# Expert units that add into the output rows themselves, in place of a combine stage at the end

## The edit

Routing writes x after attention straight into the output rows in HBM, and the tokens' weights, in order of token and choice, into a small array in HBM (wflat). In each unit GpSimd issues four more gathers behind the next unit's weights, for each row tile the 128 weights of its rows (4 bytes each) and the 128 output rows as they stand. They wait for the scatter of the unit before to have landed. VectorE, in place of ScalarE, makes `weight * result + old row` from PSUM, and the scatter goes to the output rows. Slots without a token have an index out of bounds and are skipped. The zeroing of yrows during attention and the combine stage are gone.

```diff
...
-                    sp.dma_start(yrows[0:B * S * 2].rearrange("(p g r) d -> g p (r d)", p=P, g=4 * NQ)[ds(q * 4, 4)]
-                                 .rearrange("g p x -> p g x"), zeros[:].unsqueeze(1).to_broadcast([P, 4, ZC])).then_inc(y_zeroed, 16)
...
-                    sp.dma_start(x1rows[b], X[:, b]).then_inc(x1_out, 16)
+                    sp.dma_start(out[b], X[:, b]).then_inc(x1_out, 16)
...
+                sp.wait_ge(weighed, 1)
+                sp.dma_start(wflat.rearrange("(b p j k) o -> p b (j k o)", b=B, p=P, j=J),
+                             by_row.rearrange("p (b j) k -> p b (j k)", b=B)).then_inc(weights_out, 16)
...
-                then(v.tensor_tensor(W[:], W[:], valid[:], ALU.mult))
+                v.tensor_tensor(by_row.rearrange("p c k -> p k c"), W[:], valid[:], ALU.mult).then_inc(weighed, 1)
...
+                then(v.tensor_scalar(used[:], used[:], -float(OUTSIDE), float(OUTSIDE), ALU.mult, ALU.add))
+                then(v.tensor_tensor(tabd[:], tabr[:], used[:], ALU.add))
+                then(v.tensor_copy(dest[:, 0:TILES], tabd[:]))
                 then(v.scalar_tensor_tensor(out=tabd[:], in0=tabr[:], scalar=2.0, in1=second[:], op0=ALU.mult, op1=ALU.add))
-                then(v.tensor_tensor(tabd[:], tabd[:], spare[:], ALU.subtract))
-                then(v.tensor_tensor(tabd[:], tabd[:], used[:], ALU.mult))
-                then(v.tensor_tensor(tabd[:], tabd[:], spare[:], ALU.add))
-                then(v.tensor_copy(dest[:, 0:TILES], tabd[:]))
-
-
-def build_experts(nc, c, wi_gate, wi_up, wo, xrows, yrows):
-
-
-
-
-
-    ident, rowof, dest, wrow = c["ident"], c["rowof"], c["dest"], c["wrow"]
+                then(v.tensor_tensor(tabd[:], tabd[:], used[:], ALU.add))
+                then(v.tensor_copy(wsel[:, 0:TILES], tabd[:]))
...
+                def gather_old(n):
+                    if n >= 2:
+                        pool.wait_ge(y_put, (n - 1) * UT).then_inc(passed, 1)
+                    if n >= 1:
+                        pool.wait_ge(y_out[(n - 1) % 2], 16 * UT * ((n + 1) // 2)).then_inc(passed, 1)
+                    for t in range(UT):
+                        at = n * UT + t
+                        nc.gpsimd.indirect_dma_start(
+                            out=w_slot[:, n % 2, t, 0:1], out_offset=None, in_=wflat,
+                            in_offset=bass.IndirectOffsetOnAxis(ap=wsel[:, at:at + 1].bitcast(U32), axis=0),
+                            bounds_check=2 * B * S - 1, oob_is_err=False).then_inc(old_in[n % 2], 16)
+                        nc.gpsimd.indirect_dma_start(
+                            out=old[:, n % 2, t], out_offset=None, in_=outrows,
+                            in_offset=bass.IndirectOffsetOnAxis(ap=dest[:, at:at + 1].bitcast(U32), axis=0),
+                            bounds_check=B * S - 1, oob_is_err=False).then_inc(old_in[n % 2], 16)
+
                 def scatter(n):
                     pool.wait_ge(y_put, (n + 1) * UT).then_inc(passed, 1)
                     for t in range(UT):
+                        at = n * UT + t
                         nc.gpsimd.indirect_dma_start(
-                            out=yrows, in_=ysb[:, n % 2, t], in_offset=None,
-                            out_offset=bass.IndirectOffsetOnAxis(ap=dest[:, n * UT + t:n * UT + t + 1].bitcast(U32), axis=0),
-                        ).then_inc(y_out[n % 2], 16)
+                            out=outrows, in_=ysb[:, n % 2, t], in_offset=None,
+                            out_offset=bass.IndirectOffsetOnAxis(ap=dest[:, at:at + 1].bitcast(U32), axis=0),
+                            bounds_check=B * S - 1, oob_is_err=False).then_inc(y_out[n % 2], 16)
+                nc.gpsimd.memset(w_slot[:], 0.0).then_inc(w_cleared, 1)
+                nc.gpsimd.memset(old[:], 0.0).then_inc(w_cleared, 1)
+                pool.wait_ge(w_cleared, 2).then_inc(passed, 1)
...
                     if n + 2 < UNITS:
                         gather_x(n + 2)
                         gather_w(n + 2)
+                    gather_old(n)
                 scatter(UNITS - 1)
...
-                def put(n, t):
-                    act.wait_ge(y_ready, n * UT + t + 1)
-                    at_least(act, y_out[n % 2], (n // 2) * 16 * UT)
-                    nc.scalar.copy(ysb[:, n % 2, t], yp[:, t, 0:D]).then_inc(y_put, 1)
...
-                    for v, j in after[:len(after) // 2]:
+                    for v, j in after:
                         split_hi(v, j)
-                    put(n, 0)
-                    for v, j in after[len(after) // 2:]:
-                        split_hi(v, j)
-                    put(n, 1)
...
+                def put(n, t):
+                    dve.wait_ge(y_ready, n * UT + t + 1)
+                    if t == 0:
+                        dve.wait_ge(old_in[n % 2], (n // 2 + 1) * 32 * UT)
+                        at_least(dve, y_out[n % 2], (n // 2) * 16 * UT)
+                    nc.vector.scalar_tensor_tensor(out=ysb[:, n % 2, t], in0=yp[:, t, 0:D], scalar=w_slot[:, n % 2, t, 0:1],
+                                                   in1=old[:, n % 2, t], op0=ALU.mult, op1=ALU.add).then_inc(y_put, 1)
...
+                    for v, j in after[:len(after) // 2]:
                         split_lo(v, j)
+                    put(n, 0)
+                    for v, j in after[len(after) // 2:]:
+                        split_lo(v, j)
+                    put(n, 1)
...
-def build_combine(nc, c, x1rows, yrows, out):
-
-    W = c["W"]
-    with ExitStack() as ctx:
-        def sb(n, s, t): return ctx.enter_context(nc.sbuf_tensor(n, s, t))
-        def sem(n): return ctx.enter_context(nc.semaphore(n))
-        GC = 4
-        NGR = C64 // GC
-        X = sb("x_again", [P, NGR, GC, D], F32)
-        Y = sb("y_again", [P, NGR, GC, 2, D], F32)
-        y = yrows[0:B * S * 2].rearrange("(p g r) d -> g p (r d)", p=P, g=NGR)
-        rows_in = [sem(f"c_rows_in{g}") for g in range(NGR)]
-        first_added, added, out_done = sem("first_added"), sem("c_added"), sem("out_done")
-        with nc.Block() as block:
-            @block.sync
-            def _(sp):
-                for g in range(NGR):
-                    b, j = g * GC // J, g * GC % J
-                    sp.dma_start(X[:, g], x1rows[b, :, j:j + GC]).then_inc(rows_in[g], 16)
-                    sp.dma_start(Y[:, g].rearrange("p c k d -> p (c k d)"), y[g]).then_inc(rows_in[g], 16)
-
-            @block.vector
-            def _(dve):
-                for g in range(NGR):
-                    dve.wait_ge(rows_in[g], 32)
-                    for k in range(2):
-                        for i in range(GC):
-                            n = g * GC + i
-                            if k:
-                                dve.wait_ge(first_added, n + 1)
-                            nc.vector.scalar_tensor_tensor(out=X[:, g, i], in0=Y[:, g, i, k], scalar=W[:, k, n:n + 1],
-                                                           in1=X[:, g, i], op0=ALU.mult, op1=ALU.add).then_inc(
-                                                               (first_added, added)[k], 1)
-
-            @block.scalar
-            def _(act):
-                for g in range(NGR):
-                    b, j = g * GC // J, g * GC % J
-                    act.wait_ge(added, (g + 1) * GC)
-                    nc.scalar.dma_start(out[b, :, j:j + GC], X[:, g]).then_inc(out_done, 16)
-                act.wait_ge(out_done, 16 * NGR)
...
```

More of the change, by code:

```diff
@@ L49 @@
 PADDED = -(-TILES // 32) * 32
+OUTSIDE = 1 << 16
 SLOTS = UNITS * UNIT
@@ L413, in _, with build_attend @@
                 over_batches(pe, body)
-def build_attend(nc, c, qparts, kparts, vstore, yrows):
+def build_attend(nc, c, qparts, kparts, vstore):
     X, wsum, ident = c["X"], c["wsum"], c["ident"]
@@ L438, in build_attend @@
         addend = sb("addend", [P, NC, 4, QH, J], F32)
-        ZC = C64 * 2 * D // (4 * NQ)
-        zeros = sb("zeros", [P, ZC], F32)
-        zeros_made, y_zeroed = sem("zeros_made"), sem("y_zeroed")
         scores = ps("scores", [P, SB, CH], F32)
@@ L525, in _ @@
                     rows(0, g, PROLOGUE.index(("M", g, None)) + 1)
-                sp.wait_ge(zeros_made, 1)
                 each_quad(body)
-                sp.wait_ge(y_zeroed, 16 * NQ)
             @block.gpsimd
@@ L561, in _ @@
                 pool.wait_ge(maxima_set, 1)
-                nc.gpsimd.memset(zeros[:], 0.0).then_inc(zeros_made, 1)
-                pool.wait_ge(zeros_made, 1)
                 def mask(q, s):
@@ L805, in first_floats, with build_route @@
     return X.rearrange("p b j d -> p (b j d)")[:, 0:n]
-def build_route(nc, c, gate_w, wi_gate, wi_up, wo, xrows, x1rows):
+def build_route(nc, c, gate_w, wi_gate, wi_up, wo, xrows, wflat, out):
     X, ident = c["X"], c["ident"]
-    rowof, dest, wrow, W = c["rowof"], c["dest"], c["wrow"], c["W"]
+    rowof, dest, wsel, wrow, W = c["rowof"], c["dest"], c["wsel"], c["wrow"], c["W"]
     with ExitStack() as ctx:
@@ L830, in build_route @@
```

(65 more changed lines are left out.)

## What the kernel has to compute

```python
x = x + attention(layernorm(x))              # 16 heads of 16, causal
h = layernorm(x)
p, idx = top_k(softmax(h @ gate_w.T), 2); p = p / p.sum()
out = 0
for k in range(2):
    eid, ew = idx[:, k], p[:, k]
    pos = rank of the token among those with the same eid; valid = pos < 1280
    y = (silu(h @ wi_gate[eid].T) * (h @ wi_up[eid].T)) @ wo[eid].T
    out = out + where(valid, ew * y, 0)
x = x + out
```

## Baseline

| | before |
|---|---|
| median of 3 runs | 3459.97 us (3456.09 to 3460.61) |
| profiled execution, its own time | 3462.22 us |
| span of the profile | 3460.5 us |
| TensorE busy | 3088.0 us (89%) |
| VectorE busy | 2700.1 us (78%) |
| ScalarE busy | 2323.9 us (67%) |
| GpSimd busy | 800.5 us (23%) |
| in 2500 to 2600 us (experts): TensorE, VectorE, ScalarE, GpSimd | 100.0, 80.2, 72.9, 45.3 us |
| granted TensorE clock in 2500 to 2600 us | 1.00 of full speed |
| one weight slice on VectorE (L1317, 852 of them) | 691 ns |
| weight gathers, issue to landing: gate, up, out | 5.8, 8.1, 9.4 us |

### Profiler output for the unedited kernel

The page is one execution under the profiler, slowest core; times in us unless marked ns, Lnnn a source line. Parts: engine busy times, 40 slices in busy tenths (PEclk is TensorE's granted clock), DMA queues, the critical chain, the costliest instruction groups (busy, mean ns, idle before and its releaser), DMA issues. The chain is left out here.

```text
span 3460.5 us, 64873 instructions
## 1 busy us (share of the span) xinstructions
PE 3088.0 (89%) x23334; PEld 2094.1 (61%) x23334; DVE 2700.1 (78%) x4607; ACT 2323.9 (67%) x5151; POOL 800.5 (23%) x856
## 2 busy tenths in 40 slices
PE   6875999999999999999998558999999999999980
PEld 4443344434434443344343238999999999999980
DVE  5436788898888888888885588888888888888856
ACT  2330777777778777777877457777777777777750
POOL 0001011111111111111111003444444444444420
PEclk9995899999999999999999858999999999999995
DMA  7762122111112221111120414655555555555539
GB/s 255 216 222 66 45 63 63 58 54 55 39 45 63 63 63 50 60 43 47 51 63 14 170 61 171 212 212 212 204 204 206 207 211 212 211 214 208 204 111 388
DMA packets 116998, 459.74 MB, mean 133 GB/s; under 512 B 22609, under 2 KB 24657, under 8 KB 83921
## 3 DMA queue, kind: packets, MB, share of 16 engines
q0 software_dynamic: 43872, 257.46, 20.8%
q1 hardware_dynamic: 69936, 188.81, 16.6%
q10 hardware_dynamic: 2880, 9.44, 0.7%
HBM read 343.68 MB, written 110.89 MB: 131 GB/s over the span
## 5 line engine op out<-in xcount | busy, mean ns | idle before, releaser
L609 ACT ACTIVATE probs<-scores 128x512 f32<-128x512 f32 (+3 forms) x2560 | 1226.9, 531 | 425.3 <-PE scores L754 376.7
L625 DVE TENSOR_REDUCE maxima<-fill 128x2 f32<-128x1024 f32 x768 | 909.2, 1221 | 114.0 <-PE fill L707 107.9
L1317 DVE TENSOR_TENSOR w_lo<-X,w_hi 128x512 fp32r<-128x512 f32 x852 | 575.6, 691 | 179.4 <-ACT w_hi L1266 146.7
L754 PE MATMUL scores<-Q,K 50*128 50x512 f32 (+3 forms) x2560 | 599.4, 465 | 72.6 <-ACT probs L609 51.6
L1376 PE MATMUL gu<-x_hi,w_hi 128*128 128x256 f32 x2272 | 643.9, 283 | 1.4 <-DVE x_lo L1322 1.4
L1376 PE MATMUL gu<-x_hi,w_lo 128*128 128x256 f32 x2272 | 643.6, 283 | 0.0
L1376 PE MATMUL gu<-x_lo,w_hi 128*128 128x256 f32 x2272 | 643.6, 283 | 0.0
L754 PEld LDWEIGHTS scores<-Q,K 50*128 50x128 f32 x2560 | 244.5, 187 | 647.2 <-ACT probs L609 611.6
L770 PE MATMUL acc<-probs,V 128*32 128x512 f32 (+3 forms) x5120 | 607.5, 554 | 0.9 <-POOL probs L570 0.9
L1266 ACT CAST w_hi<-X 128x512 fp32r<-128x512 f32 x852 | 514.3, 622 | 135.8 <-DMA X<-wi_up_in,wrow 121.6
L1376 PEld LDWEIGHTS gu<-x_hi,w_hi 128*128 128x128 f32 x2272 | 437.0, 192 | 1.8 <-DVE x_lo L1322 1.8
(11 more groups left out here) (199 smaller groups left out, 3833.8 us busy)
## 6 DMA issues: line engine op xcount, KB each, us to landing
qparts<-parts SPq DMA_DIRECT2D x128, 128.0 KB, 2.2
kparts<-parts SPq DMA_DIRECT2D x128, 128.0 KB, 2.3
vstore<-vst SPq DMA_DIRECT2D x16, 1024.0 KB, 4.4
Q<-qparts SPq DMA_DIRECT2D x128, 128.0 KB
K<-kparts SPq DMA_DIRECT2D x128, 128.0 KB
V<-vstore SPq DMA_DIRECT2D x16, 1024.0 KB, 15.9
yrows<-zeros SPq DMA_DIRECT2D x16, 1024.0 KB, 4.0
y_again<-yrows SPq DMA_DIRECT2D x16, 1024.0 KB, 26.7
```

What stands on the lines that cost most here:

```text
L609: nc.scalar.activation(probs[:, s % NP, h, c0:CH], scores[:, bank(s * QH + h, par, SB, NS * QH), c0:CH], ACT.Exp, scale=SCALE).then_inc(pr ...
L625: last = nc.vector.tensor_reduce(maxima[:, g, :, hp, t4, part], both, AXX, ALU.max)
L754: last = mm(scores[:, bank(n + a, par, SB, NS * QH), c0:CH], K[r0:r0 + KROWS, par, kt // 4, hp, kt % 4 * P:(kt % 4 + 1) * P], Q[r0:r0 + KR ...
L1317: nc.vector.tensor_tensor(w_lo[:, n % 2, i, c0:c0 + SLICE], raw[:, n % 2, i, c0:c0 + SLICE], w_hi[:, n % 2, i, c0:c0 + SLICE].bitcast(F32) ...
```

## Measured

The edit cost 3.7% of the run time.

| | before | changed |
|---|---|---|
| median of 4 runs | 3460.29 us | 3591.88 us (3587.12 to 3593.51) |
| ratio to before | 1 | 1.0369, 95% interval 1.0349 to 1.0389 |
| span of the profile | 3460.5 us | 3590.1 us |
| first scatter starts | 2122.4 us | 2122.2 us |
| scatter of the last unit starts | 3361.9 us | 3583.6 us |

The kernel became slower by 3.7%. The stages ahead of the experts are as long as before, so the 129.6 us between the spans are two numbers: the 70 intervals between the units' scatters grew by 221.9 us together, and the tail shrank by 92.1 us.

A forecast was written before the change was run, and what follows sets the result against it. Before: expert stage bound by TensorE, 17.6 us a unit. Changed: a loop of 0.8 + 8.3 + 9.4 + 1.0 + 2.4 = 21.9 us; about 69 units +290 us, less 86 us, near 3660 us, range 3510 to 3730 us.

The forecast's parts named there:

- Loop and direction: Expert units: gathers wait for the previous unit's scatter, tiles wait for gathers; 4.3 us more per unit, slower at chance 0.90.
- Held behind the weights: GpSimd's DMA queue: new gathers wait behind the weight gathers, 3 MB in 12.2 us, and add 1.0 us.
- The issue bound as a rival: GpSimd's eleven issues bound the loop if the queue doesn't hold gathers: 19.6 us, +140 us, 3515 us; no separate chance.
- The size of the loop: Expert unit, scatter to next scatter: 0.8 + 8.3 + 9.4 + 1.0 + 2.4 = 21.9 us, 4.3 us over before.
- scatter to the issue of the last weight piece: GpSimd in each unit: the last weight gather starts 8.3 us after the scatter starts.
- its landing: DMA in each unit: the last weight gather lands 9.4 us after its issue.
- the old rows behind it: DMA queue in each unit: the new gathers' 256 KB and small packets take an estimated 1.0 us.
- put, slices, put and the handover to GpSimd: VectorE: tiles 0.48 us each, two weight slices 1.4 us, 2.4 us together; 0.8 us from copy end to scatter.
- The count and the tail: Whole kernel: over about 69 units +290 us, less 86 us for the removed combine stage at the end.
- The ways to end faster: Expert units: strongest way, issues and landings overlap so the loop fits in 17.6 us, giving 3375 us; faster 0.08.
- stalls that lower TensorE's clock: TensorE in the expert stage: a cause toward a slower end than forecast; no size or separate chance given.

## Afterwards

### Why the change made the kernel slower, and what the prediction had right

**Main cause.** The change gives each expert unit a read of output rows that must follow the scatter of the unit before. That closes a loop over GpSimd, its DMA queue and VectorE that is 21.0 us long, where a unit took 17.7 us of TensorE. With the same eleven indirect DMAs, bytes and VectorE operations, but the old rows read from an array that nothing writes, one unit ahead, the kernel took 3376.0 us and TensorE was busy for 1198.9 of the 1200 us from 2150 to 3350 us. The loop alone costs 216 us; taking combine away gives back 92 us.

**Loop and direction: right.** The prediction said that the gathers of unit n wait for the scatter of unit n-1, that unit n's results wait for the gathers, and that buffers can't hide what returns each unit. The scatter starts 3.0 us after the first put begins, and that put follows a still stand of 5 us on VectorE.

**Held behind the weights: right, and tested.** It said that the old rows stand behind 3 MB of weights. With the tokens' weights moved out of the way the last old rows were issued 2.9 us sooner, and the put started 0.06 us sooner; with a quarter of the weight bytes they landed 2.9 us after their issue in place of 5.7 us. The Trainium skill, "DMA: Bandwidth & Descriptors", section "Two DMAs through the same engine are not ordered", states that within one queue of one DMA engine descriptors start in order but are pipelined. The packets of one unit of the changed kernel agree: the old rows' first gather was issued at 2616.66 us, but its 4 KB packets started only from 2621.7 us on; of the 384 weight packets of 8 KB 331 had started by 2621 us and the last one started at 2622.4 us. The landings are not in strict order: by the median the first tile's old rows land 0.5 us before the last weight piece, which was issued 2.7 us ahead of them, and the second tile's 1.0 us after it.

**The issue bound as a rival: not the limit, but close.** If the queue didn't hold the old rows back, the prediction had the loop bound by its eleven DMA issues, at 19.6 us a unit and 3515 us. With the weights cut to a quarter a unit took 19.4 us and the kernel 3490 us in the one run made. The sum comes out well in part because its terms offset each other: 14.0 us said and 13.5 us measured to the last issue, 2.4 and 2.8 us to land, 3.2 and 3.0 us for the rest. With no bytes in front, 13.3 us to the last issue, 2.5 us to land (as the scatter does) and 3.0 us would still make 18.8 us, an estimate, above the 17.7 us of TensorE; no run shows it.

**The size of the loop: the step that was off.** The sum was 21.9 us, 4.3 us over a unit; measured 21.0 us, 3.3 us over. Term by term: scatter to the issue of the last weight piece, 8.3 us said, 7.73 us measured; its landing 9.4 and 9.2 us; the old rows behind it 1.0 and 1.0 us; put, slices, put and the handover to GpSimd 3.2 and 3.0 us. The largest error is that the issue times of the old kernel were taken for the changed one. There a weight piece was issued every 1.4 us and the last one 8.6 us after the scatter by the median of its units; in the changed kernel every 1.25 us, since GpSimd was busy 0.95 us with one in place of 1.12 us by the mean. Why it issues faster was not tried.

**The count and the tail.** The gain was put at 86 us, the length of the stretch in which combine ran; from the start of the last scatter to the end it was 98.6 us before and 6.5 us after, so 92 us. The loss was put at about 69 units of over 4 us, 290 us (69 times the 4.3 us of its own sum is 297 us); it was 222 us over 70 intervals, of which the last two, whose units gather no more weights, took only 14.7 and 16.8 us. Hence 3592 us where 3660 us were said, inside the range of 3510 to 3730 us.

**The ways to end faster.** A loop that fits into 17.6 us would have given 3375 us, and with the loop taken away the kernel did take 3376 us; the condition wasn't met in any kernel that kept the dependence. The prediction also named stalls that lower TensorE's clock. In the changed kernel the granted clock was 0.98 from 2150 to 3350 us, against 1.00 before, and the loop doesn't run over TensorE; so this had little weight at most.

**Why weights first.** With the old rows ahead of the weights the kernel took 3898 us, 25.5 us a unit. The two transfers share one queue, and each unit needs both in it: the later one ends the loop. The weights are the longer, so here they go first.

### What to carry to other kernels

Before folding a last stage into a loop, ask whether an iteration now reads what the one before wrote, and add up the loop that this closes: issue by issue, with the landing behind whatever else is in that queue. Free time on every engine doesn't help there. An engine that is 23% busy with work nobody waited for becomes the pace when its order is on that path; the 92 us of a stage at the end were cheaper than 3.2 us, by the mean, in each of 70 units.

### What the runs showed of the hardware

- A gather of 128 times 4 bytes took as long to land as one of 128 KB, 5.3 and 5.7 us, behind the weights; with a quarter of the weights 2.6 and 2.9 us. To issue it takes GpSimd as long too, 1.2 and 1.0 us by the mean.
- GpSimd's scatter issues took 1.03 us by the mean in the changed kernel and 1.34 us when VectorE put both row tiles one right after the other. VectorE was splitting weights for 45% of their time in the one and 65% in the other; whether that is the cause wasn't tried.
- With the old rows gathered ahead of the weights TensorE was busy 75 of 100 us in 3000 to 3100 us, and the granted clock there was 0.86; with 88 of 100 us in the changed kernel it was 1.00. Whether the idle time is what lowers it wasn't tried.
